# Three or four gathered chunks of a message-passing layer share one bank, one copy and one fold

**Profiler page.** One profiled execution on the slowest core, in us unless ns is written; L12 is line 12 of the kernel. 1 busy time (PEld: TensorE's weight loads), 2 busy tenths in 40 slices (PEclk: granted clock), 3 DMA queues, 4 the chain that ended last, 5 costly groups with the idle time before them and its releaser, 6 DMA issues.

```text
span 2011.5 us, 22868 instructions
## 1 busy us (share of the span) xinstructions
PE 1575.7 (78%) x7214; PEld 688.0 (34%) x7214; DVE 1309.7 (65%) x2538; ACT 971.1 (48%) x1262; POOL 1027.9 (51%) x1070
## 2 busy tenths in 40 slices
PE   2767788869787787876888887877967887777968
PEld 1223333335442222332433232333423322324445
DVE  7667777776675676755585666675565775665644
ACT  3434444434435565554436556564345664564411
POOL 3766665665144566655056666662246665651033
PEclk8887888978889888988889998999888988989979
DMA  7655655665265566655166666662456665663733
GB/s 254 189 167 159 178 169 162 177 217 160 72 193 172 170 185 182 185 162 154 53 209 171 194 197 183 188 203 82 126 172 197 195 190 169 186 190 105 265 130 115
DMA packets 119099, 343.30 MB, mean 171 GB/s; under 512 B 20712, under 2 KB 24892, under 8 KB 118718
## 3 DMA queue, kind: packets, MB, share of 16 engines
q0 software_dynamic: 85248, 278.41, 47.8%
q1 hardware_dynamic: 32318, 60.78, 9.3%
q10 hardware_dynamic: 1408, 2.56, 0.5%
HBM read 323.61 MB, written 19.96 MB: 171 GB/s over the span
## 4 chain that ended last, share of the span: by engine, by line
PE 49%; DVE 19%; issue 11%; another core or an unknown queue 9%; ACT 8%; DMA 2%; DVEq 1%; POOL 1%; ACTq 0%; POOLq 0%
PE ps L1902 44%; DVE ring L1075 9%; ACT ring L1681 5%; PE ps L1975 3%; DVE lg L1131 2%; ACT zT L1726 1%; DVE aggT L1495 1%; DVE onehot L1066 1%; PE ps L2060 1%; ACT parts L1690 1%; DVE aggT L1132 1%; DVEq L1118 1%; DMA aggT<-pair_table,token_i 1%; DMA zT<-pair_table,token_i 0%
## 5 line engine op out<-in xcount | busy, mean ns | idle before, releaser
L878 POOL DMA_INDIRECT ring<-x_table,idxT x1014 | 985.4, 972 | 799.7 <-issue 274.7
L1075 DVE SCALAR_TENSOR_TENSOR ring<-ps,wT,ring 128x512 f32<-128x512 f32 x930 | 627.5, 742 | 7.3 <-issue 2.0
L1681 ACT ACTIVATE ring<-ring 128x1536 f32<-128x1536 f32 (+1 forms) x313 | 463.2, 1514 | 200.1 <-DVE ring L1075 141.0
L1902 PE MATMUL ps<-ring,onehot 128*32 128x512 f32 x2028 | 417.9, 683 | 102.9 <-ACT ring L1681 48.3
L1902 PE MATMUL ps<-ring,zT 128*128 128x512 bf16 x1080 | 298.8, 403 | 154.9 <-issue 105.1
L1726 ACT ACTIVATE zT<-ps 128x512 f32<-128x512 f32 x336 | 194.3, 599 | 366.6 <-PE ps L1902 206.8
L1131 DVE TENSOR_REDUCE lg<-ps 128x128 f32<-128x512 f32 x208 | 142.9, 687 | 288.2 <-PE ps L1975 127.6
L1902 PE MATMUL ps<-zT,xT 128*32 128x512 f32 (+2 forms) x752 | 221.2, 691 | 0.0
L1902 PEld LDWEIGHTS ps<-ring,zT 128*128 128x128 bf16 x1080 | 97.7, 100 | 303.0 <-issue 162.1
L1902 PEld LDWEIGHTS ps<-ring,onehot 128*32 128x32 f32 x2028 | 87.6, 118 | 312.4 <-issue 253.3
L1902 PE MATMUL ps<-aggT,w 128*128 128x256 f32 (+2 forms) x512 | 154.9, 455 | 13.1 <-DVE aggT L1132 9.6
(11 more groups left out here) (328 smaller groups left out, 1408.3 us busy)
## 6 DMA issues: line engine op xcount, KB each, us to landing
ring<-x_table,idxT POOLq DMA_INDIRECT x1014
zT<-slot_table SPq DMA_DIRECT2D x36, 312.5 KB
w<-in_L_gnn_W SPq DMA_DIRECT2D x8, 1024.0 KB
ring<-in_L_ffn_W SPq DMA_DIRECT2D x16, 512.0 KB, 9.7
x_table<-ring SPq DMA_DIRECT2D x24, 250.0 KB
x_table<-ring SPq DMA_DIRECT2D x9, 256.0 KB
stage<-in_x ACTq DMA_DIRECT2D x9, 256.0 KB
pair_table<-mix SPq DMA_DIRECT2D x9, 256.0 KB
```

The lines of the kernel that those rows point to most:

```text
L878: gp.indirect_dma_start(out=to, out_offset=None, in_=table[:, :], in_offset=bass.IndirectOffsetOnAxis(ap=idx, axis=0)).then_inc(done, 16)
L1075: ins = v.scalar_tensor_tensor(out=at[:, u, :], in0=terms[:, :], scalar=wT[:, c, u:u + 1], in1=at[:, u, :], op0=ALU.mult, op1=ALU.add)
L1681: a.activation(at, at, ACT.Relu).then_inc(relu_done, 1)
L1902: return nc.tensor.matmul(o, lhsT, rhs, start=start, stop=stop)
```

**Old kernel.**

| what | value |
|---|---|
| time, median of 3 (lowest to highest) | 1718.32 us (1718.08 to 1723.47) |
| span of the profiled execution | 2011.5 us |
| TensorE busy | 1575.7 us, 78% |
| VectorE busy | 1309.7 us, 65% |
| GpSimd busy | 1027.9 us, 51% |
| ScalarE busy | 971.1 us, 48% |
| mean granted TensorE clock | 0.887 |

**Reference program.**

```python
def _gine_layer(x, src, dst, edge_attr, eps, We, be, W1, b1, gamma, beta, W2, b2):
    e = edge_attr @ We + be
    m = jax.nn.relu(x[src] + e)
    agg = jax.ops.segment_sum(m, dst, num_segments=x.shape[0])
    h = ((1.0 + eps) * x + agg) @ W1 + b1
    ...
    return jax.nn.relu(h @ W2 + b2)

xn = _layernorm(x, axis=-1)
x = x + _L0_gnn_ref(xn, ...) + _L0_mix_ref(xn[None], ...)[0]     # 4 layers; linear attention
x = x + _L0_ffn_ref(_layernorm(x, axis=-1)[None], ...)[0]        # 8 experts, one per node
```

**Patch.** Gathered chunks now form sets of three (mixed layers) or four (layer 0). A step still gathers six tiles, but these are the next tiles of all chunks of the set in turn, and each chunk has one column group of the bank to itself. The bank is copied, folded and added to `aggT` once per set, one add per chunk, with no group sum. In the mixed layers the picked tiles move to other column groups, steps 1 and 2 come before chunk 0, and some of the next layer product's parts (`EARLY_MIXED`) stand later. The picked chunks keep their fold and their group sum.

```diff
-    EARLY_MIXED = {21: [0], 22: [1], 24: [2], 25: [3], 27: [4], 28: [5], 30: [6], 31: [7], 36: [8], 37: [9, 10], 38: [11]}
+    EARLY_MIXED = {21: [0], 22: [1], 24: [2], 25: [3], 30: [4], 31: [5], 33: [6], 34: [7], 36: [8], 37: [9, 10], 38: [11]}
...
+    def width_of(l):
+        return EVERY - 1 if l in MIXED else G
...
+    COPY_BEHIND, FOLD_BEHIND, FLUSH_BEHIND = 1, 2, 3
+    def step_tiles(l, j):
         if j == 0:
+            return [(0, 0, chunks_of(l, 0).index(0))]
+        w, chunks = width_of(l), chunks_of(l, set_of(l, j))
+        lo = (j - 1) % w * U
+        return [(chunks[m % w], m // w, m % w) for m in range(lo, lo + U)]
...
-    LATER_LANE = [(2, True, False), (3, True, False),
-                  (2, False, False), (3, False, False),
-                  (2, False, False), (3, False, False), (0, True, True), (1, True, True), (2, False, True), (3, False, True)]
+    LATER_LANE = [(3, s == 0, False) for s in range(SW - G)] + [(0, True, True), (1, True, True), (2, True, True), (3, False, True)]
...
+                for u in sorted({u for _, u, _ in tiles}):          # one_hots, layer 0
+                    xs = [x for x, tile in enumerate(tiles) if tile[1] == u]
+                    c, r = tiles[xs[0]][0], len(xs)
+                    ins = v.tensor_tensor(onehot[:, k, xs[0]:xs[0] + r, :], ...)
...
-                step(v.tensor_reduce(group_sum, bank[:, :].rearrange("p (a g n) -> p a n g", a=KD, g=G), AX.X, ALU.add))
-                v.tensor_tensor(at, group_sum, at, ALU.add).then_inc(flushed, 1)
+            def flush_set(l, s):
+                bases = [base_of(c) for c in chunks_of(l, s)]
+                v.wait_ge(window_done, SB[l] + s + 1)
+                for i, c in enumerate(chunks_of(l, s)):
+                    v.wait_ge(flushed, l * (NC + 1) + 3 + ORDER[l]["j", c])
+                    at = aggT[:, :, bass.ds(bases[i], WIN)]
+                    v.tensor_tensor(at, by_tile(ps[2])[:, :, i * WIN:(i + 1) * WIN], at, ALU.add).then_inc(flushed, 1)
...
-            def parts_copy(l, j):
+            def parts_copy(l, s):
...
+                q, b = slice(0, len(chunks_of(l, s)) * WIN), (SB[l] + s) % 2
+                a.activation(parts[q, b, :], ps[b][q, :], ACT.Copy).then_inc(parts_out, 1)
...
+            def sum_tiles(l, j, xs):
+                k, b = slot_of(l, j), (SB[l] + set_of(l, j)) % 2
+                for x in xs:
+                    c, u, g = step_tiles(l, j)[x]
+                    ins = mm(ps[b][g * WIN:(g + 1) * WIN, :], onehot[:, k, x, :], rows_of(l, j)[:, x, :],
+                             u == 0, u == U - 1 or c == 0)
+                return ins
+            def group_sums(l, j, places=()):
+                S = SB[l] + set_of(l, j)
+                if S >= 2 and (j == 0 or set_of(l, j) != set_of(l, j - 1)):
+                    pe.wait_ge(parts_out, S - 1)
                 for p, part in enumerate(parts_of(l, j)):
+                    if p < len(places):
+                        place_rows(l, places[p])
                     pe.wait_ge(relu_done, l_sums(l, j) + p + 1)
...
+            def fold_set(l, s):
+                pe.wait_ge(parts_out, SB[l] + s + 1)
+                pe.wait_ge(flushed, l * (NC + 1) + 3 + (ORDER[l]["j", chunks_of(l, s - 1)[-1]] + 1 if s > 0 else 0))
+                q = slice(0, len(chunks_of(l, s)) * WIN)
                 for m in range(KD):
+                    ins = pe.transpose(ps[2][:, m * P:m * P + q.stop], parts[q, (SB[l] + s) % 2, m * P:(m + 1) * P], ident[q, q])
                 ins.then_inc(window_done, 1)
```

More of the change, by code:

```diff
@@ L69, in build_gps_block @@
     SU = SORTED * U
-    LEAD = 4
     assert len(READS) == U and READS[-1] == SW - 1 and SORTED < EVERY
-    gathered = [[c for c in range(NC) if l not in MIXED or c not in picked] for l in range(L)]
-    NJ = [len(g) for g in gathered]
+    NJ = [NC - NQ if l in MIXED else NC for l in range(L)]
     JB = [sum(NJ[:l]) for l in range(L + 1)]
@@ L112, in parts_of, with set_of, chunks_of, last_step @@
     def parts_of(l, j):
-        if j == 0:
[L115 to L118, removed]
+        return [range(1)] if j == 0 else [range(FIRST_PART), range(FIRST_PART, U)]
+    def width_of(l):
+        return EVERY - 1 if l in MIXED else G
+    def set_of(l, j):
+        if l in MIXED:
+            return max(j - 1, 0) // width_of(l)
+        return -(-j // width_of(l))
+    def chunks_of(l, s):
+        if l in MIXED:
+            return [s * EVERY + 1 + i for i in range(EVERY - 1)] + ([0] if s == 0 else [])
+        return [(s - 1) * G + 1 + i for i in range(G)] if s > 0 else [0]
+    NSET = [NQ if l in MIXED else NQ + 1 for l in range(L)]
+    SB = [sum(NSET[:l]) for l in range(L + 1)]
+    assert FULL == NQ * G == NQ * EVERY
+    def last_step(l, s):
+        return (s + 1) * width_of(l) if l in MIXED else s * width_of(l)
+    def sets_at(l, j, behind):
+        return [s for s in range(NSET[l] - 1) if last_step(l, s) + behind == j]
+    COPY_BEHIND, FOLD_BEHIND, FLUSH_BEHIND = 1, 2, 3
+    def step_tiles(l, j):
+        if j == 0:
+            return [(0, 0, chunks_of(l, 0).index(0))]
+        w, chunks = width_of(l), chunks_of(l, set_of(l, j))
+        lo = (j - 1) % w * U
+        return [(chunks[m % w], m // w, m % w) for m in range(lo, lo + U)]
+    AHEAD_STEPS = 3
+    def sum_order(l):
+        return [1, 2, 0, *range(3, NJ[l])] if l in MIXED else list(range(NJ[l]))
+    def done(l, j):
+        return sum_order(l).index(j) + 1
     def l_sums(l, j):
-        return sum(len(parts_of(m, i)) for m in range(l + 1) for i in range(j if m == l else NJ[m] - FINE))
+        before = sum(len(parts_of(m, i)) for m in range(l) for i in range(NJ[m] - FINE))
+        return before + sum(len(parts_of(l, i)) for i in sum_order(l)[:done(l, j) - 1])
     def slot_of(l, j):
@@ L889, in messages @@
                     if l in MIXED:
[L890 to L895, removed]
+                        for j in range(1, 1 + AHEAD_STEPS):
+                            for x, (c, u, _) in enumerate(step_tiles(l, j)):
+                                if u == g:
+                                    gather(slots[:, slot_of(l, j), x, :], got[slot_of(l, j)], idxT[:, c, u:u + 1])
+                for j in range(1 + AHEAD_STEPS if l in MIXED else 1, NJ[l]):
                     k, f = slot_of(l, j), fine_of(l, j)
                     if j > RING[l]:
-                        gp.wait_ge(parts_done, JB[l] + j - RING[l] + 1)
+                        gp.wait_ge(parts_done, JB[l] + done(l, j - RING[l]))
                     elif l == 0 and (j - 1) * U < NT:
@@ L903, in messages @@
                     held = l in MIXED and j == RING[l]
[L904 to L908, removed]
+                    for x in [*range(SPARE, U), *range(SPARE)] if held else range(U):
+                        if held and x < SPARE:
+                            gp.wait_ge(rest_ready, split_before(l) + x + SPARE + 3)
+                        c, u, _ = step_tiles(l, j)[x]
+                        gather(slots[:, k, x, :], got[k] if f is None else last_got[f][x // PAIR], idxT[:, c, u:u + 1])
                 gp.wait_ge(left_known, 1)
@@ L1073, in add_tiles @@
                     v.wait_ge(terms_ready, 1)
-                for u in tiles:
-                    ins = v.scalar_tensor_tensor(out=at[:, u, :], in0=terms[:, :], scalar=wT[:, c, u:u + 1],
-                                                 in1=at[:, u, :], op0=ALU.mult, op1=ALU.add)
+                for x in xs:
+                    c, u, _ = tiles[x]
+                    ins = v.scalar_tensor_tensor(out=at[:, x, :], in0=terms[:, :], scalar=wT[:, c, u:u + 1],
+                                                 in1=at[:, x, :], op0=ALU.mult, op1=ALU.add)
                 return ins
@@ L1111, in add_fine, with base_of, flush_sets, flush_pick @@
                 if f == FINE - 1:
[L1112 to L1125, removed]
+                    flush_set(l, NSET[l] - 1)
+            def base_of(c):
+                return v.value_load(base_i[0:1, c:c + 1], min_val=0, max_val=N - 1)
+            def flush_set(l, s):
[5 more added lines that the diff above has]
+                    v.tensor_tensor(at, by_tile(ps[2])[:, :, i * WIN:(i + 1) * WIN], at, ALU.add).then_inc(flushed, 1)
+            def flush_sets(l, j):
+                for s in sets_at(l, j, FLUSH_BEHIND):
+                    flush_set(l, s)
+            def flush_pick(l, q):
+                base = base_of(picked[q])
+                v.wait_ge(pick_window, QB[l] + q + 1)
+                v.wait_ge(flushed, l * (NC + 1) + 3 + ORDER[l]["q", q])
                 at = aggT[:, :, bass.ds(base, WIN)]
-                if c == 0:
-                    v.tensor_tensor(at, by_tile(bank)[:, :, 0:WIN], at, ALU.add).then_inc(flushed, 1)
-                    return
-                step(v.tensor_reduce(group_sum, bank[:, :].rearrange("p (a g n) -> p a n g", a=KD, g=G), AX.X, ALU.add))
```

(22 more changed lines are left out.)

141 lines of the change are left out of this document (58 added, 83 removed).

**Estimate beforehand.** It took four engines passing chunks on in the gather loops, none full, as the bound; 51 us from mixed layers plus 12 from layer 0 gave 63 of 2011.5 us, about 54 of 1718: 1665 us, range 1622 to 1708.

**After the run.** Faster: a run takes 1.5% less time than it did.

The kernel after takes 1692.55 us (median of 4 runs, 1691.55 to 1697.70) against 1720.89 us before (1718.08 to 1724.90): a ratio of 0.9845, 95% interval 0.9821 to 0.9868. It is 28 us faster, 1.55%, where the forecast said 54 us.

The account below looks back on a forecast made before the run.

Parts of the forecast that it names:

- 54 us: Whole kernel: 63 us saved of the profiled 2011.5, or 3.1%, about 54 us of 1718; chance of faster 0.84.
- the room in the loop: Layer 2's gather loop: GpSimd's 43.1 us wait for buffers in 220 us is the most the stretch can give back.
- 16 removed folds: Layer 2's stretch of 220 us: 16 of 24 folds go, taken as worth 10 us, over half of TensorE's 17.4 us.
- the forecast 51 us for the folds of layers 1 to 3: Three mixed layers: 27 folds fewer in each, 17 us a layer, 51 us in all.
- the forecast 12 us: Layer 0: 39 folds fewer at 0.3 us each, 12 us, as its one-hots come in two instructions instead of one.
- the chain that ended last: Chain through the removed lines: 3% folds, 2% reductions, 1% copies, so this work sets the end.
- The removed work: Layer 2's stretch: 16 folds (17.4 us) off TensorE, 16 copies (9.4 us) off ScalarE, 24 reductions (16.5 us) off VectorE.
- The counter-mechanism it named: Picked chunks: three lost matmul overlaps in each of 39 cost 75 us against 63, ending about 1728; slower had chance 0.09.

Follow-up runs that it names:

- the two traces that were compared: One profiled execution each: the unchanged kernel before, traced a second time, spanning 1716.1 us, and the kernel after, whose stretches sum to 1689.8 us.
- the usual trace: The kernel before, unchanged, traced a second time: span 1716.1 us.
- the first trace: The kernel before, unchanged, in the trace behind the prediction: span 2011.5 us, where an execution usually takes about 1720.

**Why the forecast had the direction right and the size twice too large.**

**The main cause.** The kernel became 28 us faster, 1692.6 instead of 1720.9 us, and not 54, because the forecast put the gain into the gather loops, which had little room for it. In the loops of layers 1 to 3, past their first steps, GpSimd issues one gather per 1.26 us, and the kernel before already ran there at that rate: layer 2 needs 126.3 us for its gathers 100 to 200 both before and after. The removed folds (each turns a bank of sums over on TensorE), copies and group sums were done within the time that the gathers take anyway. TensorE was busy for 174.0 of 181 us there, yet taking work from it didn't shorten the loop: leaving out two of three folds, copies, group sums and adds in the old order left these three loops at 315.1, 315.7 and 316.2 us (317.5, 315.3 and 315.0 before). In the two traces that were compared, 17 us came off the first steps of layers 1 to 3, where another order of the sums frees one of the buffers for gathers earlier, 19 us came off the layer ends (from a layer's last gather to the matrix products behind it), and 11 us were lost again to a lower TensorE clock.

**The step that failed: the room in the loop.** The forecast took 43.1 us of GpSimd's wait for buffers in 220 us as what the loop could give back, and gave each of 16 removed folds there about 0.6 us. That number came from an execution of 2011.5 us. In a trace of the usual length 143 gathers take 181 us, with 2.7 us of such waits. So of the forecast 51 us for the folds of layers 1 to 3, almost nothing was there. The loops of these layers did become 17 us shorter, but from another part of the change: step 1 is now summed before chunk 0, whose gather is issued late, so the first buffer comes free sooner. With that order alone undone these loops were 16.0 us longer again and the kernel took 1704.7 us instead of 1692.6. In layer 0 the forecast 12 us were 1.0. The forecast also reasoned that folds hold 3% of the chain that ended last, so that they set the end. They hold 3% of it, some 51 us, in the usual trace too, and yet leaving out two of three folds and copies gave some 5 us.

**What the forecast did not have: the layer ends.** Behind the last gather of a layer GpSimd's rate counts no more, and the engines work off what they lag behind. The way from the last gather to the layer's dense stage, its two matrix products, shrank from 84.4 to 65.7 us over four layers. Leaving out only the group sums on VectorE in the kernel before made it 74.9 us and the kernel 13 us faster; leaving out only two of three folds and copies made it 78.3 us and the kernel some 5 us faster. The last folds themselves don't matter: without two of them in each layer there was no gain (ratio 1.0012, 0.9995 to 1.0030). So work in the loops is paid for behind them. With the removed folds and group sums done again inside the loops of the kernel after, the loops of layers 1 to 3 stayed as short (932.5 us in all, 930.7 after), but the layer ends grew by 10.7 us and layer 0's loop by 12.7, and the kernel took 1718.8 us, nearly the time before. Why layer 0's loop grew by more than the change had taken off it isn't shown; the repeated work stood in one bunch per set.

**What took some of it back: the clock.** Over the four dense stages and what follows them the kernel after is 11.4 us slower with the same instructions, since the granted clock in the first three is 0.82 to 0.85 where it was 0.90 to 0.94. TensorE idled more just ahead of them, at the end of layer 1 for instance, where it was busy for 13.2 of 18 us after and 17.3 of 21 before. With four matmuls of no use in the waits of each layer's last step the clock rose to 0.94 in two of the three, 9.8 of the 11.4 us came back, and the kernel took 1680.7 us instead of 1692.6. The same matmuls gave the kernel before nothing. These stretches are of single traces, but whole executions say the same: without two of three folds and copies alone, the kernel before had a mean granted clock of 0.918 to 0.931 in ten executions, where twenty of the unchanged kernel had 0.935 to 0.945.

**Where the forecast was right, and where by luck.** The removed work was counted rightly, and the time moved the way it said, but for another reason. Once gathers are out of the way this work does count in the loops: with 145 of 1018 gathers left out in both kernels the gap between them was 50 us (1667.7 against 1617.3). That this is near the forecast 54 is in part luck: in the two traces, which lie 60.5 us apart, only 24.5 us stand in the loops of layers 1 to 3 past their first 50 gathers, where the forecast had 51 for these loops. The counter-mechanism it named, that picked tiles in one column group lose their overlap, did occur: in 181 us of layer 2 their matmuls keep TensorE busy for 56.7 us (147 of them), where 136 took 32.1 before. So TensorE's busy time fell by only 5.6 us in this stretch, although the folds' own fell by 12.4. The length of the loops doesn't show it, since gathers set the pace there, 1.26 us each; what it costs elsewhere wasn't tried.

**What stays open.** Why the execution of the first trace took 2011.5 us isn't known. TensorE was slower in it: in the stretch of 143 gathers its granted clock was 0.94 where the usual trace has 0.99, and the weight loads of its matmuls, folds aside, waited 76.2 us on their own issue instead of 47.2. What the later place of some of the next layer's products does, which the change also moved, wasn't tried by itself. Nor was it tried what makes up the 2.6 us for which TensorE waits on its own issue at the start of some dense stages.

**What to carry to other kernels.**

Compare the span of a profiled execution with the measured time before taking any wait from it as room to gain; where the span was 17% longer, as here, the waits in it were nearly all of the difference. For a queue of like transfers take its pace from start to start, multiply by their number, and see how near to that the loop already runs: here, work removed behind such a floor was worth something only where the queue had run out, at the ends of the layers. When work is taken from TensorE ahead of a dense stage, read the granted clock of that stage again; a few idle-time matmuls may be worth more than they cost.

**What the runs showed of the hardware.**

The busy share hid the engine that set the pace: in the loop GpSimd counts as busy for 137.8 of 181 us, 76%, yet it is hardly ever free, because each gather of 0.96 us is followed by 0.30 us of issue that no view counts as work; its waits for buffers are 2.7 us of the 181 before and 3.7 after. The Trainium skill, Perfetto Trace Analysis, section "GPSIMD Engine Instruction", advises to time GpSimd's instructions by the start-to-start spacing of consecutive ones and not by the reported duration. The trace agrees: the spacing of 1.25 us explains the loop, the reported 957 ns doesn't. The same page's section "Identifying the Most-Contended Engine" takes occupancy as a fair measure of how close GpSimd is to its limit; here the measurement differs, for a loop that the gathers all but fill shows 76%, and leaving out 145 of the gathers took 75 us off the kernel after.

Less TensorE work made TensorE slower in the stage behind it: the granted clock of the first three dense stages fell from 0.90 to 0.94 down to 0.82 to 0.85, a mean over stretches at 2.4 and at 1.2 GHz. The Trainium skill, TensorE: Matmul & The Clock Gate, Part 1, says that the slower clock is the default and that activity lifts it. The runs agree: matmuls of no use brought the clock of two of these stages to 1.00.
